# Graph layer and mixture of experts: equal edge rows, casts by ScalarE, ranks ahead of the scatters, bias in the gather

## What was changed

The edge list is loaded as 128 rows of 1562 edges, and the 64 edges left over as one further column. VectorE's six casts into the pieces become ScalarE copies that run during the histogram, and the pieces are stored piece by piece. Of the 12 rank steps of a chunk 9 rather than 3 are put ahead of the scatter matmuls; ScalarE takes all 14 evacuations before the node work. The add of the bias moves from the sort to the first 14 rounds of the gather. VectorE no longer waits for the fill of `runs_out` before the first chunk.

```diff
-        pieces = late[...].bitcast(BF16).rearrange("p (t w) -> p t w", w=PARTS_W)
+        pieces = late[...].bitcast(BF16).rearrange("p (w t) -> p w t", w=PARTS_W)
...
-            sp.wait_ge(s_made, 1)
-            for q in range(QUARTERS):
-                if q * QCOLS < LAST:
-                    spread(src, src_sb, q * QCOLS, QCOLS, s_src[q])
...
-            sp.wait_ge(s_made, 3)
-            spread(dst, dst_sb, 0, COLS, s_edge)
-            spread(edge_weight, ew_sb, 0, COLS, s_edge)
+            def columns(eng, ap, to, at, n, s):
+                eng.dma_start(to[:, at:at + n], ap[0:WHOLE * P].rearrange("(p t) -> p t", t=WHOLE)[:, at:at + n]).then_inc(s, 16)
+            def left_over(eng, ap, to, s):
+                eng.dma_start(to[0:LEFT, WHOLE:WHOLE + 1], ap[WHOLE * P:EDGES].rearrange("(p t) -> p t", t=1)).then_inc(s, 16)
+            for q in range(QUARTERS - 1):
+                columns(sp, src, src_sb, q * QCOLS, QCOLS, s_src[q])
+            columns(sp, src, src_sb, (QUARTERS - 1) * QCOLS, WHOLE - (QUARTERS - 1) * QCOLS, s_src[QUARTERS - 1])
+            columns(sp, dst, dst_sb, 0, WHOLE, s_edge)
+            columns(sp, edge_weight, ew_sb, 0, WHOLE, s_edge)
+            sp.wait_ge(s_made, 3)
+            left_over(sp, src, src_sb, s_src[QUARTERS - 1])
+            left_over(sp, dst, dst_sb, s_edge)
+            left_over(sp, edge_weight, ew_sb, s_edge)
...
+            sp.wait_ge(s_cast, 6)
             load_nodes(0)
...
-                        for g in range(3):
+                        for g in range(9):
                             count_rank(j + 1, g)
                     for k in range(PTILES):
-                        if more and k % 3 == 0:
-                            count_rank(j + 1, 3 + k // 3)
+                        if more and k % 4 == 0 and k < 12:
+                            count_rank(j + 1, 9 + k // 4)
                         spread_tile(j, b, k)
...
                     for k in range(PTILES):
-                        if more and k % 3 == 0 and k // 3 < 4:
-                            count_rank(j + 1, 8 + k // 3)
                         spread_tile(j, b, PTILES + k)
...
+            act.wait_ge(s_edge, 64)
+            a.copy(pieces[:, 3, :], ew_sb[:, :]).then_inc(s_cast, 1)
+            act.wait_ge(s_recs, 3)
+            a.copy(pieces[:, 0, :], tmp_sb[:, :]).then_inc(s_cast, 1)
+            a.copy(pieces[:, 1, :], dst_sb[:, :]).then_inc(s_cast, 1)
+            act.wait_ge(s_left, 1)
+            a.copy(pieces[:, 4, :], ew_sb[:, :]).then_inc(s_cast, 1)
+            act.wait_ge(s_recs, 4)
+            a.copy(pieces[:, 2, :], src_sb[:, :]).then_inc(s_cast, 1)
+            act.wait_ge(s_left, 2)
+            a.copy(pieces[:, 5, :], ew_sb[:, :]).then_inc(s_cast, 1)
...
                     if more:
-                        for g in range(5):
+                        for g in range(GRPS):
                             evac(j + 1, g)
                     if b == 0:
                         normalize(i, 0)
                         normalize(i, 1)
-                    if more:
-                        for g in range(5, 10):
-                            evac(j + 1, g)
...
-            for q in range(QUARTERS):
+            per = NCH // QUARTERS
+            for q in range(2):
                 bins_of(q)
-                hist_chunks(q * NCH // QUARTERS, (q + 1) * NCH // QUARTERS)
-            link(v.tensor_scalar(src_sb[:, :], src_sb[:, :], P - 1, None, ALU.bitwise_and))
-            v.tensor_copy(pieces[:, :, 2], src_sb[:, :]).then_inc(s_recs, 1)
...
-            for w in range(3, PARTS_W):
-                link(v.tensor_copy(pieces[:, :, w], ew_sb[:, :]))
-                if w < PARTS_W - 1:
-                    link(v.tensor_tensor(ew_sb[:, :], ew_sb[:, :], pieces[:, :, w], ALU.subtract))
+                hist_chunks(q * per, (q + 1) * per)
+            bins_of(2)
+            dve.wait_ge(s_edge, 64)
...
+            hist_chunks(2 * per, 2 * per + 3)
+            dve.wait_ge(s_cast, 1)
+            v.tensor_tensor(ew_sb[:, :], ew_sb[:, :], pieces[:, 3, :], ALU.subtract).then_inc(s_left, 1)
+            hist_chunks(2 * per + 3, 3 * per)
+            dve.wait_ge(s_cast, 4)
+            bins_of(3)
+            v.tensor_scalar(src_sb[:, :], src_sb[:, :], P - 1, None, ALU.bitwise_and).then_inc(s_recs, 1)
+            hist_chunks(3 * per, 4 * per - 3)
+            v.tensor_tensor(ew_sb[:, :], ew_sb[:, :], pieces[:, 4, :], ALU.subtract).then_inc(s_left, 1)
+            hist_chunks(4 * per - 3, 4 * per)
...
             def node_bias(i):
-                dve.wait_ge(s_norm, PAIRS * (i + 1))
                 v.tensor_tensor(acc[:, bass.ds(LNT * i, LNT), :], ...
...
                 sort_chunk(i, 0, scale=True)
-                if not is_first(i):
-                    node_bias(i - 1)
                 sort_chunk(i, 1, scale=False)
-            dve.wait_ge(s_fill, 16 * (FILLS + 1))
             chunk_hot(0)
...
-            def sum_tiles(i):
+            def sum_tiles(i, bias):
...
                         add_sum(i, b, k, where[k % PER])
+                if bias:
+                    dve.wait_ge(s_acc, 2 * LOADT * (i + 1))
+                    node_bias(i)
+                    dve.wait_ge(s_x1, i + 1)
```

More of the change, by code:

```diff
@@ L44 @@
 COLS = CHUNK * NCH
-assert COLS * P >= EDGES
-LAST = EDGES - (P - 1) * COLS
-assert 0 < LAST <= COLS
+WHOLE = EDGES // P
+LEFT = EDGES - WHOLE * P
+assert WHOLE < COLS and 0 < LEFT < P
 QUARTERS = 4
 QCOLS = COLS // QUARTERS
+assert WHOLE > (QUARTERS - 1) * QCOLS
 BINS = NT
@@ L181, in gnn_moe @@
         vals_at = 0
-        pieces = late[:, 0:COLS * PARTS_W // 2].bitcast(BF16).rearrange("p (t w) -> p t w", w=PARTS_W)
+        pieces = late[:, 0:COLS * PARTS_W // 2].bitcast(BF16).rearrange("p (w t) -> p w t", w=PARTS_W)
         bins16 = sb("bins16", [P, COLS], BF16)
@@ L373, in gnn_moe @@
         s_const, s_made, s_recs = sem("s_const"), sem("s_made"), sem("s_recs")
+        s_cast, s_left = sem("s_cast"), sem("s_left")
         s_fill, s_zero, s_zeroed = sem("s_fill"), sem("s_zero"), sem("s_zeroed")
@@ L431, in _ @@
         def _(sp):
[L432 to L439, removed]
-            sp.wait_ge(s_made, 1)
-            for q in range(QUARTERS):
-                if q * QCOLS < LAST:
-                    spread(src, src_sb, q * QCOLS, QCOLS, s_src[q])
-                else:
-                    sp.dma_start(src_sb[0:P - 1, q * QCOLS:(q + 1) * QCOLS],
-                                 src[0:full].rearrange("(p t) -> p t", t=COLS)[:, q * QCOLS:(q + 1) * QCOLS]).then_inc(s_src[q], 16)
+            def columns(eng, ap, to, at, n, s):
[7 more added lines that the diff above has]
+            columns(sp, edge_weight, ew_sb, 0, WHOLE, s_edge)
             sp.wait_ge(s_made, 3)
-            spread(dst, dst_sb, 0, COLS, s_edge)
-            spread(edge_weight, ew_sb, 0, COLS, s_edge)
+            left_over(sp, src, src_sb, s_src[QUARTERS - 1])
+            left_over(sp, dst, dst_sb, s_edge)
+            left_over(sp, edge_weight, ew_sb, s_edge)
             for ap, t in ((gb, gb_sb), (br, br_sb)):
@@ L959, in widen @@
                     act.wait_ge(s_sort, done(SORT, f"vals{PIECES - 1}", j - 1))
-                a.copy(vals2[:, :, :, :], pieces[:, bass.ds(CHUNK * j, CHUNK), :].unsqueeze(3)
+                a.copy(vals2[:, :, :, :], pieces[:, :, bass.ds(CHUNK * j, CHUNK)].rearrange("p w t -> p t w").unsqueeze(3)
                        .broadcast_to([P, CHUNK, PARTS_W, 2])).then_inc(s_vals2, 1)
@@ L1053, in sort_chunks @@
                         take_T(i, 3)
-                    if more:
-                        for g in range(10, GRPS):
-                            evac(j + 1, g)
                     if b:
@@ L1204, in link @@
                 dve.wait_ge(s, link_count[0])
-            v.memset(src_sb[96:P, LAST:COLS], NT * P).then_inc(s_made, 1)
-            v.memset(dst_sb[96:P, LAST:COLS], -1).then_inc(s_made, 1)
-            v.memset(ew_sb[96:P, LAST:COLS], 0.0).then_inc(s_made, 1)
+            v.memset(src_sb[:, WHOLE:COLS], NT * P).then_inc(s_made, 1)
+            v.memset(dst_sb[:, WHOLE:COLS], -1).then_inc(s_made, 1)
+            v.memset(ew_sb[:, WHOLE:COLS], 0.0).then_inc(s_made, 1)
             v.memset(ones[:, :], 1.0).then_inc(s_made, 1)
@@ L1227, in bins_of @@
                 cols = slice(q * QCOLS, (q + 1) * QCOLS)
-                dve.wait_ge(s_src[q], 32 if q * QCOLS < LAST else 16)
+                dve.wait_ge(s_src[q], 32 if q == QUARTERS - 1 else 16)
                 link(v.tensor_scalar(tmp_sb[:, cols], src_sb[:, cols], 7, None, ALU.arith_shift_right))
@@ L1236, in hist_chunks @@
                     one_hot(j, hist_hot[j % 2])
-            for q in range(QUARTERS):
+            per = NCH // QUARTERS
+            for q in range(2):
                 bins_of(q)
-                hist_chunks(q * NCH // QUARTERS, (q + 1) * NCH // QUARTERS)
-            link(v.tensor_scalar(src_sb[:, :], src_sb[:, :], P - 1, None, ALU.bitwise_and))
```

(28 more changed lines are left out.)

## What the kernel has to compute

```python
def _gnn(x, src, dst, w, weight, b):              # x: 12500 x 256, src is the row that is summed into
    h = jnp.matmul(x, weight)
    return jax.ops.segment_sum(w[:, None] * h[dst], src, num_segments=12500) + b

def _ffn(x, gamma, beta, Wr, br, W1, b1, W2, b2):
    xn = layernorm(x) * gamma + beta
    top_vals, top_idx = jax.lax.top_k(xn @ Wr + br, 2)
    w = softmax(top_vals)
    ...                                           # sum over the two experts e of a row:
    y += (gelu(xn @ W1[e] + b1[e]) @ W2[e] + b2[e]) * w_e
    return y

x = x + _gnn(layernorm(x), src, dst, edge_weight, L0_gnn_weight, L0_gnn_b)
x = x + _ffn(layernorm(x), ...)
```

## Baseline

| what | value |
|---|---|
| median of 3 runs | 4579.8 us (4577.08 to 4580.61) |
| profiled execution, its span | 4577.96 us, 4576.2 us |
| TensorE matmuls busy | 3189.1 us (70%) |
| VectorE busy | 2884.7 us (63%) |
| ScalarE busy | 843.4 us (18%) |
| GpSimd busy | 2853.7 us (62%) |
| DMA in the first three of 40 slices | 25, 1, 70 GB/s |
| a store of 1792 KB (`sums<-acc`) | 15.5 us from issue to landing |
| 12 to 104 us: TensorE, VectorE busy; DMA | 5.13 us, 6.74 us; 28 GB/s, mean share 0.08 |
| 256 to 1200 us (the sort): TensorE, VectorE, GpSimd busy | 628.32, 817.22, 612.34 us |
| 1250 to 3250 us (gather): TensorE, VectorE, GpSimd busy | 1541.89, 1120.52, 1511.89 us |

### Its profile

The page is one execution under the profiler, slowest core; times in us unless marked ns, Lnnn a source line. Parts: engine busy times, 40 slices in busy tenths (PEclk is TensorE's granted clock), DMA queues, the critical chain, the costliest instruction groups (busy, mean ns, idle before and its releaser), DMA issues. The chain is left out here.

```text
span 4576.2 us, 63425 instructions
## 1 busy us (share of the span) xinstructions
PE 3189.1 (70%) x15672; PEld 2002.8 (44%) x15673; DVE 2884.7 (63%) x6734; ACT 843.4 (18%) x1739; POOL 2853.7 (62%) x2606
## 2 busy tenths in 40 slices
PE   1566666667477878777877777777774447888884
PEld 0344444445333333333333333333333436777773
DVE  1978888888555555555555555555547865665663
ACT  0023333333100000000000000000005643333331
POOL 0016666776777777777777777777763774444442
PEclk9867788888767666666666667676655559999997
DMA  0022211011033333333333333333386334444446
GB/s 25 1 70 69 95 53 31 22 35 33 22 106 106 106 106 106 106 106 106 106 106 106 106 106 106 106 106 107 104 80 205 135 108 77 76 75 80 75 75 151
DMA packets 222516, 400.36 MB, mean 87 GB/s; under 512 B 53843, under 2 KB 155014, under 8 KB 220030
## 3 DMA queue, kind: packets, MB, share of 16 engines
q0 software_dynamic: 137216, 282.92, 25.7%
q1 hardware_dynamic: 77694, 100.02, 7.1%
q10 hardware_dynamic: 7552, 16.78, 1.0%
HBM read 303.88 MB, written 108.73 MB: 90 GB/s over the span
## 5 line engine op out<-in xcount | busy, mean ns | idle before, releaser
L851 PE MATMUL psum<-rows,lohot 128*128 128x256 f32 x3456 | 1671.0, 601 | 513.0 <-issue 265.0
L640 POOL DMA_INDIRECT rows<-h_rows,fold x1728 | 1636.3, 947 | 551.4 <-issue 475.0
L851 PEld LDWEIGHTS psum<-rows,lohot 128*128 128x128 f32 x3456 | 787.1, 274 | 1372.7 <-DVE lohot L1480 795.4
L1489 DVE TENSOR_TENSOR acc<-acc,psum 128x256 f32 x1728 | 728.1, 421 | 922.2 <-PE psum L851 912.2
L616 POOL DMA_INDIRECT runs_out<-rec_out,addr x448 | 644.4, 1438 | 589.9 <-issue 580.0
L1480 DVE TENSOR_SCALAR lohot<-ramp,fold 128x128 f32<-128x128 f32 x1728 | 612.6, 360 | 66.5 <-issue 61.4
L675 POOL DMA_INDIRECT sums<-rows,node_st x212 | 339.0, 1599 | 410.8 <-DMA sums<-rows,node_st 336.6
L749 PE MATMUL psum<-lovals,rows 128*128 128x192 bf16 x3136 | 345.8, 263 | 107.6 <-DVE lovals L1404 107.6
L1096 ACT CAST fold<-psum 128x32 int32<-128x32 f32 x54 | 10.1, 186 | 2074.0 <-PE psum L834 1956.7
L895 PE MATMUL psum<-acc,late 128*128 x2544 | 306.2, 283 | 97.8 <-DVE late L1715 97.8
L749 PEld LDWEIGHTS psum<-lovals,rows 128*128 128x128 bf16 x3136 | 291.7, 105 | 174.5 <-DVE lovals L1404 127.2
(11 more groups left out here) (236 smaller groups left out, 2864.3 us busy)
## 6 DMA issues: line engine op xcount, KB each, us to landing
rows<-h_rows,fold POOLq DMA_INDIRECT x1728, 2.7
late<-expert_in SPq DMA_DIRECT2D x106, 260.0 KB, 3.3
sums<-acc SPq DMA_DIRECT2D x7, 1792.0 KB, 15.5
out_dram<-sums SPq DMA_DIRECT2D x4, 3125.0 KB, 26.3
acc<-in_x_dram SPq DMA_DIRECT2D x13, 896.0 KB
h_rows<-late SPq DMA_DIRECT2D x42, 256.0 KB, 2.2
acc<-in_L_ffn_W_dram ACTq DMA_DIRECT2D x16, 512.0 KB, 8.7
weight_pairs<-acc ACTq DMA_DIRECT2D x8, 1024.0 KB, 5.2
```

What stands on the lines that cost most here:

```text
L640: pool.indirect_dma_start(out=rows[:, slot_k, :], out_offset=None, in_=h_rows[:, :], in_offset=bass.IndirectOffsetOnAxis(ap=rec_idx[:, b, ...
L851: mm(bank[k % 4][:, 0:D], pick[:, k % 4, :], rows[:, k % PER, :], start=True, stop=True).then_inc(s_sum, 1)
L1489: v.tensor_tensor(at, at, bank[k % 4][:, 0:D], ALU.add).then_inc(s_acc, 1)
```

## A guess before measuring

VectorE, idle behind TensorE's delayed start, bounds histogram and sort; GpSimd paces the gather. Load 76 + casts 17 + fill wait 3 + sort 95 - gather 20 = 171 us off 4580: 4410 us, range 4362 to 4462.

## Measured

Run time went down by 4.6%.

The changed kernel takes 4366.66 us (median of 4 runs, 4365.73 to 4368.98) against 4578.53 us beside it: a ratio of 0.9538, 95% interval 0.9521 to 0.9554, or 212 us less. Its profiled execution took 4365.73 us, with a span of 4363.9 us.

The account below looks back on a forecast made before the run.

Parts of the forecast that it names:

- The casts: Opening, histogram bounded by VectorE: six casts of about 2.79 us go to ScalarE, so 16.7 us leave the path.
- The load: Opening: 128 equal rows spread over DMA engines, so TensorE starts near 28 us instead of 104, 76 us gained.
- The fill wait: Opening, before the first chunk: dropping it gives only some 3 us, because the node load behind it must still land.
- The order of the ranks: Sort: with nine of twelve ranks ahead, about 70 us of VectorE's 94.5 us wait for the first scatter piece goes.
- GpSimd as the next limit of the sort: Sort: GpSimd's scatters and gaps make 27.8 us of a chunk's 33, so 95 of 98 us are counted.
- The bias in the gather: Gather: 14 bias adds with drains return 34 us at most; part hides behind 16 row buffers, so 20 us lost.

## Review

### Why the prediction was right where it was, and where it was not

The forecast was 171 us less, 4410 us, between 4362 and 4462; measured were 212 us less, 4366.66 us, near the lower end of the range. The main causes are two of equal size. Loading the edge list in 128 rows freed a small table that stood behind it in the queue: the new load alone, in the kernel before, gave 88 us. Putting the matmuls that rank the next chunk's edges ahead of the scatter matmuls took away VectorE's wait for TensorE: with the old order put back alone the kernel lost 88 us. The casts gave 13, the dropped fill wait 4, the move of the bias 1.6 (within the spread of the runs), and some 20 us came in a stage whose code is unchanged. By stages, the opening gave 101.6 us (96 forecast), the sort 113.6 (95 forecast), the gather cost 22.4 (20 forecast), and the experts gave 20.3 (nothing forecast).

**The load: mechanism right, size too small (76 us forecast, 88 measured).** The prediction said that 127 rows keep about one DMA engine busy, and that TensorE is held by a table queued behind the edge list. Both were shown: cutting the new load into 127 rows and 1 brought 25 GB/s, one packet at a time, and 85.06 us of idle time on VectorE back, 126 rows and 2 did not; and loading the table first, with the slow load as it was, gave 85 us too. The mis-sized term was the time of the spread load: the forecast took its rate from a store, 1792 KB in 15.5 us, but the load came at up to 392 GB/s, and TensorE's first histogram matmul started at 12.93 us instead of the 28 that were counted. The start that was set against the 28 was also misread: 104 us is where VectorE went on, and TensorE itself had started at 99.09 us. So TensorE's start moved by 86 us.

**The casts (17 us forecast, 13 measured): right but for 4 us.** Six casts of about 2.79 us left VectorE and ran on ScalarE in 1.50 us each. The rest of the conversions came into the histogram, and VectorE now waits there twice for TensorE, 1.29 and 2.59 us, which is about what is missing.

**The fill wait (3 us forecast, 4 measured)** is worth little, as was said, because the node load behind the fill still has to land: without the wait VectorE waits 12.35 us for it. With the wait put back alone the kernel took 4371.00 us against 4366.66. The 4 us are the ranks of the first chunk, which without the wait are made while the node load lands.

**The order of the ranks: the wait was right, what made it long was half wrong, and the size too small (70 us forecast, 88 measured).** The prediction said that VectorE waits 94.5 us for the first piece of scatter matmuls, that these are mixed with rank matmuls that wait for ScalarE, and that most of the wait would go. It fell to 11.6 us. But TensorE did not wait for ScalarE within the piece looked at, and only 6.8 us in the whole sort. What the prediction missed is TensorE's clock: before, TensorE stood still for 3.35 us ahead of the piece and ran most of it at the lower level, six scatter matmuls in 1.14 us; with the ranks ahead it has risen before the piece, and runs eight in 0.83 us. The piece fell from 5.75 to 3.15 us in the mean of the chunks. By an estimate from the timelines of one chunk some three quarters of that are the clock and one quarter the two rank steps that no longer stand inside; no run separates them. The mean granted clock over the sort was 0.80 before, 0.86 after, and 0.78 with the old order put back.

**GpSimd as the next limit of the sort: this step failed.** It was to hold back 3 of 98 us in the sort. The sort gave 113.6 us and now takes 832.1 / 28 = 29.7 us a chunk, with GpSimd's scatters of 1427 ns and gaps of 0.3 us, so 16 x 1.73 = 27.6 us: close, but VectorE still sets the pace. Adding the bias there again made the sort 26.0 us longer, nearly the full 28 us of the adds.

**The bias in the gather: the size came out (20 us forecast, 22.4 measured), by luck, as its mechanism failed.** The prediction had the adds hold up the loop of TensorE and VectorE, with a part hidden behind the row buffers. What is paid is GpSimd's own time: the fetch of rows that it makes during a 2.03-us add lasts 1.62 to 2.73 us instead of 0.95, which makes 21.8 us over 14 adds. TensorE's idle time of about 4 us between two rounds costs nothing where no add stands. With the bias in the sort again no fetch lasted over 1.01 us and the gather took 2196.5 us, as before. As a move it brought almost nothing: 26.0 us there for 22.3 here. No run varied the add, so what in it holds the fetch stays open.

**The experts: not foreseen, and open.** The prediction had this stage unchanged; it fell from 750.0 to 729.8 us, and without that the kernel would have taken about 4387 us. The loss is mostly in one place. In the kernel before, the first pair of scatter adds of a step starts on average 3.82 us after the second pair of the step before has been issued, in the changed one 3.57 us; the other gap is 3.01 and 3.00 us. Over 53 steps the first makes some 13 us, and GpSimd's issue of an add (212 of them, 1599 ns before and 1571 after) another 6. The stage took 725 to 730 us in the changed kernel and in all six kernels that undo one part of it or cut its load in two, and 750 to 754 us in the kernel before and the three made from it, among them the one with the new load alone and the one that only declares the two new semaphores. So undoing the order of the ranks, the move of the bias, the casts or the dropped wait one by one does not lose it, and neither the load nor the semaphores bring it alone; the other parts were not put into the kernel before one by one. Whether several parts do it, or where the program lies in memory, was not tried.

### What to carry to other kernels

Before a slow load is made faster, look at what stands behind it in the same queue: here one moved line gave 85 us where the new load gave 88. A flat, low rate in a profile is worth a look at the number of rows: here 127 came at 25 GB/s where 126 and 128 came at 231 and 271. Work that one engine does between two waits of another belongs ahead of the waits; here that also let TensorE reach its upper clock level before the work that VectorE waited for, and the order gave 88 us. Moving work to an engine that has time to spare is worth nothing if it holds the engine that sets the pace: 28 us of adds left VectorE in the sort, and GpSimd's longer fetches in the gather took almost all of it back (1.6 us were left, within the spread of the runs).

### What the runs showed of the hardware that was not expected

- One row decides the rate of a load: 127 rows came at 25 GB/s, 126 at a mean of 231 GB/s, 128 at a mean of 271 GB/s.
- While a transfer of 127 rows is under way, the issue of those behind it is held as well: the queue spent up to 29.8 us on issuing a single row of 6 KB, and 0.43 us on 781 KB when the load was spread.
- A VectorE add of 2.03 us (128x1792, f32) holds the indirect DMA that GpSimd issues meanwhile: 1.62 to 2.73 us instead of 0.95, at all 14 adds and nowhere else in the gather.
- VectorE casts 1568 elements per partition from 4 bytes to bf16 in 2.79 us where it writes every sixth element; ScalarE did it in 1.50 us writing them side by side, and VectorE's subtraction of such a piece fell from 2.24 to 1.79 us.
- The same instructions of the experts' stage took 725 to 730 us in one family of kernels and 750 to 754 us in the other, steady from run to run, with the lost time in the waits between scatter adds.
